# Graph network kernel: the one-hot sources of ten groups split six to ACT and four to DVE, in place of five each

**Profile.** The page is one execution under the profiler, slowest core; times in us unless marked ns, Lnnn a source line. Parts: engine busy times, 40 slices in busy tenths (PEclk is TensorE's granted clock), DMA queues, the critical chain, the costliest instruction groups (busy, mean ns, idle before and its releaser), DMA issues.

```text
span 7727.9 us, 266564 instructions
## 1 busy us (share of the span) xinstructions
PE 6010.5 (78%) x100278; PEld 5332.5 (69%) x100279; DVE 4763.1 (62%) x7117; ACT 3984.3 (52%) x6935; POOL 4105.5 (53%) x4193
## 2 busy tenths in 40 slices
PE   4666667676666666666666599999969999999998
PEld 3455555555555555555555488888869999999998
DVE  3777777777777777787778899999940011110000
ACT  3566666666666666666666588888820000003333
POOL 0677777777777777777777388888810000000000
PEclk7788877787877778787788799999989999999999
DMA  6788888888888888888887599999978888889997
GB/s 204 232 259 253 262 251 259 253 259 254 256 259 249 260 244 257 252 265 252 258 257 214 168 317 315 317 316 315 316 228 265 266 280 278 277 255 200 205 202 168
DMA packets 1739322, 1970.01 MB, mean 255 GB/s; under 512 B 896197, under 2 KB 1403383, under 8 KB 1738055
## 3 DMA queue, kind: packets, MB, share of 16 engines
q1 hardware_dynamic: 1333896, 1343.53, 60.8%
q10 hardware_dynamic: 304534, 455.61, 18.6%
q0 software_dynamic: 100000, 158.60, 6.5%
HBM read 1258.29 MB, written 621.93 MB: 243 GB/s over the span
## 4 chain that ended last, share of the span: by engine, by line
PE 43%; issue 16%; DVE 13%; DMA 10%; ACT 8%; POOL 5%; ACTq 3%; SPq 1%; DVEq 1%; POOLq 0%
PE pG L2007 10%; DMA cA<-stg 8%; PE pT L1902 6%; ACT stg L2215 4%; POOL recB L1320 3%; PE pT L2007 3%; PE pG L2059 3%; PE pG L2046 2%; PE pT L1906 2%; PE pR L2007 2%; DVE msum L1688 2%; PE pG L1971 2%; PE pG L1858 2%; DVE doh L1507 2%; ACT dfar L2182 2%
## 5 line engine op out<-in xcount | busy, mean ns | idle before, releaser
L1320 POOL DMA_INDIRECT recB<-rec,qpos x3125 | 3064.7, 981 | 1209.1 <-issue 981.1
L1902 PE MATMUL pT<-soh,doh 128*128 128x128 bf16 x10600 | 1641.5, 254 | 868.8 <-ACT stg L2215 823.1
L2215 ACT CAST stg<-pT 128x512 fp8e4<-128x512 f32 x2650 | 1479.4, 586 | 602.3 <-PE pT L1902 493.3
L1902 PEld LDWEIGHTS pT<-soh,doh 128*128 128x128 bf16 x10600 | 979.1, 112 | 1040.8 <-ACT stg L2215 942.4
L1906 PE MATMUL pT<-car,qidb 128*128 128x256 fp8e4 x2597 | 865.0, 333 | 0.0
L1515 DVE TENSOR_REDUCE val<-pG 128x5 f32<-128x490 f32 x628 | 416.7, 664 | 628.1 <-PE pG L1869 626.7
L1971 PE MATMUL pG<-mpl,doh 128*128 128x144 bf16 x10388 | 763.2, 226 | 33.4 <-POOL mpl L1341 24.7
L1507 DVE TENSOR_TENSOR doh<-dm,pG 128x2560 bf16<-128x2560 bf16 x530 | 784.1, 1480 | 3.7 <-ACT dm L2280 3.1
L1507 DVE TENSOR_TENSOR doh<-smd,pG 128x2560 bf16<-128x2560 bf16 x530 | 783.0, 1477 | 0.0
L1971 PEld LDWEIGHTS pG<-mpl,doh 128*128 128x128 bf16 x10388 | 665.9, 96 | 62.0 <-POOL mpl L1341 49.9
L1338 POOL TENSOR_TENSOR mpl<-mpl 128x480 f32<-128x480 f32 x530 | 522.8, 986 | 286.5 <-ACT mpl L2305 285.1
(11 more groups left out here) (248 smaller groups left out, 14867.6 us busy)
## 6 DMA issues: line engine op xcount, KB each, us to landing
recB<-zt ACTq DMA_DIRECT2D x100, 2425.5 KB
brec<-recB SPq DMA_DIRECT2D x477, 495.0 KB
erec<-recB SPq DMA_DIRECT2D x477, 495.0 KB, 5.5
cl<-cA SPq DMA_DIRECT2D x80, 2560.0 KB, 10.9
cA<-stg ACTq DMA_DIRECT2D x530, 320.0 KB
cl<-cA SPq DMA_DIRECT2D x40, 2720.0 KB, 11.3
drow<-dlD SPq DMA_DIRECT2D x157, 640.0 KB
srowB<-srD SPq DMA_DIRECT2D x265, 320.0 KB, 5.8
```

What stands on the lines that cost most here:

```text
L1320: p.indirect_dma_start(recF, bass.IndirectOffsetOnAxis(ap=qpos[:, s, c:c + 1], axis=0), rec[:, s, c, :], None).then_inc(s_sc[s], 16)
L1902: ins = t.matmul(bank[:, h * 256 + b * 128:h * 256 + b * 128 + 128], doh[:, o, 2 * e + b, h * 128:(h + 1) * 128], soh[:, o, 2 * e + b, :], ...
L2215: a.copy(stg[:, o, :, e * 256:(e + 1) * 256], B8[6 + (g * 5 + e) % 2][:, :].rearrange("p (h x) -> p h x", h=2), saturate=False).then_inc(e ...
```

**Timings so far.**

- time, median of 3 runs: 7722.41 us (7713.25 to 7737.11)
- profiled execution: 7729.84 us, span 7727.9 us
- mean granted TensorE clock: 0.872
- busy: PE, DVE, ACT, POOL: 6010.5, 4763.1, 3984.3, 4105.5 us

**Reference program.**

```python
edge_index = jnp.stack([src, dst])
h = jnp.maximum(_layernorm(x), 0.0)
x = x + _L0_gnn_ref(h, src, dst, edge_weight, W, b)   # weighted sum of h[dst] by src, then @ W + b
h = jnp.maximum(_layernorm(x), 0.0)
# second layer, _L1_gnn_ref(h, edge_attr_48, src, dst, eps):
m = jax.nn.relu(h[src] + edge_attr_48)
x = x + (1.0 + eps[0]) * h + jax.ops.segment_sum(m, dst, num_segments=12500)
h = jnp.maximum(_layernorm(x), 0.0)
x = x + _L2_gnn_ref(src, dst, h)                      # two normalised neighbour sums, self loops
h = jnp.maximum(_layernorm(x), 0.0)
x = x + _L3_gnn_ref(h, edge_index, 12500)             # one normalised neighbour sum
```

**Change tried.** ACT makes the one-hot sources of groups 1, 3, 4, 6, 8 and 9, DVE those of 0, 2, 5 and 7. Before, ACT had the odd groups and DVE the even ones. The semaphore counts follow the two lists. ACT's steps, which held one pass each in turn, now hold `none_away` of g+2 and `distances` of g+3 wherever those groups are ACT's: steps 1 and 6 hold both passes, the others one. The loads follow: a group of ACT takes an int8 row, half as long as the bf16 row of a group of DVE.

```diff
--- before.py
+++ after.py
@@ -1208,9 +1208,13 @@
             turn(11, 1, WN, 2, True)
             turn(12, 0, 2, 0, True)
 
+        BY_ACT = [1, 3, 4, 6, 8, 9]
+        BY_DVE = [g for g in range(JG) if g not in BY_ACT]
+
         def rowed(K, g):
 
-            return (m_sU, K * 5 + (g + 1) // 2) if g % 2 else (m_sT, K * 5 + g // 2 + 1)
+            return (m_sU, K * len(BY_ACT) + BY_ACT.index(g) + 1) if g in BY_ACT else \
+                (m_sT, K * len(BY_DVE) + BY_DVE.index(g) + 1)
 
         def two_steps(eng, step):
 
@@ -1657,7 +1661,7 @@
 
                     c = K * JG + g
                     r = g % 5
-                    if g % 2 == 0:
+                    if g in BY_DVE:
                         v.wait_ge(k_s[r], K * 32 + (g // 5 * 16 + 16))
                         reached(v, m_ga, c - 4)
                         n = nbk(g) * 64
@@ -2283,14 +2287,14 @@
 
                     r = g % 5
                     a.wait_ge(k_s[r], K * 32 + (g // 5 * 16 + 16))
-                    reached(a, m_sU, K * 5 + g // 2)
+                    reached(a, m_sU, K * len(BY_ACT) + BY_ACT.index(g))
                     a.activation(far[:, 0:nbk(g) * 128], srow_[:, r, 0:nbk(g) * 64].bitcast(I8), ACT.Abs,
                                  bias=nqp[:, 0:1]).then_inc(m_fr, 1)
 
                 def none_away(K, g):
 
                     c = K * JG + g
-                    a.wait_ge(m_fr, K * 5 + (g + 1) // 2)
+                    a.wait_ge(m_fr, K * len(BY_ACT) + BY_ACT.index(g) + 1)
                     reached(a, m_ga, c - 4)
                     a.activation(sT[:, g % 5, 0:nbk(g) * 128], far[:, 0:nbk(g) * 128], ACT.Relu, bias=qonf[:, 0:1],
                                  scale=-1.0).then_inc(m_sU, 1)
@@ -2303,9 +2307,9 @@
                     a.wait_ge(m_ad, c + 1)
                     reached(a, m_sc, c - 1)
                     a.activation(mpl[:, o, 0, :, :], msum[:, o, :, :], ACT.Relu).then_inc(m_re, 1)
-                    n = g + (2 if o else 3)
-                    if not (known and K == NK - 1 and n >= JG):
-                        (none_away if o else distances)(K + n // JG, n % JG)
+                    for n, part_ in ((g + 2, none_away), (g + 3, distances)):
+                        if n % JG in BY_ACT and not (known and K == NK - 1 and n >= JG):
+                            part_(K + n // JG, n % JG)
 
                 codes(0, 0)
                 codes(0, 1)
@@ -2465,10 +2469,10 @@
                     r = g % 5
                     nb = nbk(g)
                     if not (known and K * JG + g < 5):
-                        hold(sp, *((m_sT, K * 5 + (g - 3) // 2) if g % 2 else (m_sU, K * 5 + (g - 4) // 2)))
-                    tab, w = (srD8, 64) if g % 2 else (srD, 128)
+                        hold(sp, *rowed(K - (g < 5), (g - 5) % JG))
+                    tab, w = (srD8, 64) if g in BY_ACT else (srD, 128)
                     place = srow_[:, r, 0:nb * w]
-                    sp.dma_start(place.bitcast(U16) if g % 2 else place, tab.rearrange("k j s -> k (j s)")
+                    sp.dma_start(place.bitcast(U16) if g in BY_ACT else place, tab.rearrange("k j s -> k (j s)")
                                  [bass.ds(K, 1), g * GB * w:(g * GB + nb) * w].to_broadcast([128, nb * w])
                                  ).then_inc(k_s[r], 16)
```

**Estimate beforehand.** DVE was taken to set the pace: 1.36 + 1.15 - 0.73 = 1.8 us longer per chunk, times 53 = 94 us, plus some 10 us of hand-over. Forecast 7822 us, slower by 100, range 7785 to 7850.

**After the run.** Run time went up by 1.6%.

The changed kernel takes 7857.5 us (median of 8 runs, 7838.85 to 7861.98); the kernel before, measured again beside it, takes 7732.34 us (8 runs, 7713.25 to 7753.05). The ratio is 1.0157, 95% interval 1.0142 to 1.0172: slower by 121 us, by the ratio on 7732 (the two medians lie 125 us apart). The profiled execution took 7860.01 us, with a span of 7858.0 us.

What follows compares the result with a forecast made beforehand.

Steps and rivals of the forecast that it cites:

- The main cause: In steps 1 and 6 ACT holds two passes before dm while DVE has no build: 1.8 us longer per chunk, 94 us.
- DVE sets the pace of the stage: In the neighbour stage DVE is the limit, busy 298.45 of 300 us, against ACT 242.84 and PE 276.55.
- The build taken from DVE: One sT build in ten groups leaves DVE, giving back 0.73 us a chunk, 39 us over 53 chunks.
- Two stalls of DVE per chunk: DVE waits for dm before doh(4), 1.36 us, and again at step 6, 1.15 us, with no build meanwhile.
- The first pass of such a step: On ACT in a two-pass step, the next item was to start 1.25 us after the first pass.
- The allowance of 0.1 us per stall: The hand-over from dm to doh adds perhaps 0.1 us per stall, some 10 us more in all.
- The time, 7822 us: Whole kernel slower by 100 us, range 7785 to 7850; chance of slower 0.89, within 0.3% 0.04.
- The strongest way to the other side: ACT runs far enough ahead for dm; only the 39 us saved count, kernel 7683 us; chance of faster 0.07.

**Why the prediction had the cause and missed the size.**

**The main cause** was foreseen. The kernel became slower, 7732.34 to 7857.5 us, because two ACT steps of each chunk now hold two one-hot passes. The dm (ACT's copy of the destination codes) that DVE needs for its next doh (the one-hot of the destinations) stands behind both, and DVE has no build of its own to do in the meantime. In 1200 us of the stage DVE waits for dm 131.1 us, where it had waited 3.1. With only the order of ACT's program changed, dm put between the two passes, the kernel took 0.9993 of the time before (interval 0.9984 to 1.0003): the whole 121 us were gone with ACT's work unchanged. With five groups on each engine as before, but two of ACT's side by side, so that one step holds two passes, it was 1.17% slower. So it was the place of the passes, not the amount of work moved.

**DVE sets the pace of the stage**: right. It was busy 298 of 300 us, and with one build in ten groups all but left out of the kernel before, 20 us came back by the ratio.

**The build taken from DVE is worth 0.73 us a chunk, 39 us in all**: right in the changed kernel, where the two stalls less 0.73 us give by how much the chunk grew (below). It is too high as what can be had alone: with some 0.67 us of one build taken out of the kernel before, a chunk became only 0.37 us shorter, and with the order on ACT mended, only 0.10 us of the 0.73 were left. DVE then waits for dm in other places. So even without the two stalls the 39 us would not have come.

**Two stalls of DVE per chunk, of 1.36 and 1.15 us, and perhaps 0.1 us more for each at the hand-over from dm to doh**: this is the step that failed, the size of the stalls. They measured 1.59 and 1.38 us, 0.23 us longer each. The first pass of such a step had been taken at 1.25 us, the start-to-start time of a pass followed by the dm copy. But the pass behind it writes the one buffer of distances that the first still reads, so it waits for its end, and the first takes 1.44 us. With two buffers for the distances in place of one it took 1.26 us, and the chunk went from 25.81 to 25.44 us. The other 0.04 us are the hand-over: doh starts 0.23 us after dm does, not 0.19. The allowance of 0.1 us per stall was less than half of what was missing. Put right, the sum is 1.59 + 1.38 - 0.73 = 2.24 us a chunk, times 53 = 119 us. In the trace the median chunk is 2.26 us longer and the mean of all 2.17, which is 115 us.

The page "ScalarE: Activation LUTs" of the Trainium skill, section "What ACT_TABLE_LOAD costs", says that ACTIVATEs back to back overlap by about 93 ns. The trace agrees: with two buffers a pass of 1.35 us is followed by the next pass after 1.26. In the changed kernel the waiting pass starts 0.09 us after the recorded end of the first, so it loses the overlap and as much again.

**The time, 7822 us in a range of 7785 to 7850**: too low. The slowdown was forecast at 100 us (the terms themselves add up to 104) and is 121, of which the longer chunks make 115; where the other 6 us lie is not shown. The median of the kernel before was also 10 us higher over eight runs (7732.34) than over the three that the sum was added to (7722.41). Neither alone would have left the range.

**The strongest way to the other side, that ACT runs far enough ahead for dm to be in time**: it did not happen, and the reason given held. ACT can't run ahead, since in each step its relu waits for DVE's sum (msum) of the same step, and the passes stand behind the relu. The page "PSUM — Partial Sum Buffer" of the Trainium skill, section "Engine vs sequencer instructions", says that ScalarE's queue is strictly first in, first out; the trace agrees: the load of the codes for one such dm was issued at 5201.3 us and landed 4.3 us later, at 5205.6, and the dm starts at 5208.85, behind both passes.

**What to carry to other kernels.**

When work moves between two engines that hand data to each other in every step, don't add up busy times alone: follow, for each step, what stands in program order ahead of the item that the other engine waits for, and what the other has to do meanwhile. Two small tasks in one step can cost four times what the move saves (stalls of 1.59 + 1.38 = 2.97 us a chunk here, against 0.73), and putting the awaited item between them took the slowdown away, though it left no gain. For tasks in a row on one engine, take the start-to-start time from a pair with the same dependence; a shared scratch buffer makes the second wait for the first.

**What the runs showed of the hardware that had not been expected.**

A pass of ACT over 128x1280 followed by an independent instruction takes 1.25 us from start to start, although its record says 1.35; followed by one that waits for it, it takes 1.44 us. So 0.19 us hang on one dependence between neighbours, one seventh of the pass.

The part of the kernel ahead of the stage varies from profile to profile; why is open. The first distances pass starts at 4371.4 us in the profile of before, at 4386.1 in that of the change, and between 4344.2 and 4367.8 us in the four experiments, though nothing there was edited. A difference of some 15 us between the totals of two single profiles can therefore come from ahead of the stage, and it is the length of the chunk that tells what the stage does.
